# A two-layer transformer kernel: a cell's tail moved into the attention, moments one batch ahead, outputs turned in two pieces

**Profile.** One profiled execution on the slowest core, in us unless ns is written; L12 is line 12 of the kernel. 1 busy time (PEld: TensorE's weight loads), 2 busy tenths in 40 slices (PEclk: granted clock), 3 DMA queues, 4 the chain that ended last, 5 costly groups with the idle time before them and its releaser, 6 DMA issues. The chain is left out here.

```text
span 1576.3 us, 27078 instructions
## 1 busy us (share of the span) xinstructions
PE 1240.5 (79%) x9698; PEld 574.0 (36%) x9698; DVE 1188.8 (75%) x1905; ACT 644.6 (41%) x1378; POOL 882.9 (56%) x1020
## 2 busy tenths in 40 slices
PE   5959868999989998985775575544896998699996
PEld 3525433333333333333542110001232333277664
DVE  5737579999999999975774999994798776255443
ACT  3526527777777777772443010200010000044442
POOL 4626534444444444443230678888685755467776
PEclk9979969999999999996997765655898999899998
DMA  3344331111212121200000110000000200222221
GB/s 90 105 128 115 97 128 49 57 50 56 58 48 61 46 63 44 62 3 7 1 0 8 38 48 23 0 1 1 0 0 27 102 27 27 54 67 74 74 72 36
DMA packets 72722, 76.73 MB, mean 49 GB/s; under 512 B 18241, under 2 KB 62991, under 8 KB 72463
## 3 DMA queue, kind: packets, MB, share of 16 engines
q1 hardware_dynamic: 63887, 62.36, 13.9%
q0 software_dynamic: 8704, 12.64, 2.7%
HBM read 44.99 MB, written 30.48 MB: 48 GB/s over the span
## 5 line engine op out<-in xcount | busy, mean ns | idle before, releaser
L622 ACT ACTIVATE BIG<-psST 128x512 f32<-128x512 f32 (+1 forms) x768 | 361.8, 523 | 161.5 <-PE psST L583 149.2
L641 DVE TENSOR_REDUCE NM<-psS 128x2 f32<-128x1024 f32 (+3 forms) x512 | 385.9, 804 | 27.4 <-PE psS L569 27.3
L533 POOL TENSOR_SCALAR_AFFINE_SELECT BIG<-BIG 128x256 f32<-128x256 f32 x512 | 201.9, 406 | 280.4 <-ACT BIG L622 280.1
L910 POOL TENSOR_TENSOR BIG<-BIG 128x2048 f32<-128x2048 f32 x32 | 170.3, 5324 | 86.5 <-DVE BIG L1070 86.5
L1070 DVE SCALAR_TENSOR_TENSOR BIG<-BIG,relv,psA 128x1024 f32<-128x1024 f32 (+1 forms) x144 | 160.2, 1158 | 67.4 <-PE psA L1131 66.2
L596 PE MATMUL psO<-BIG 128*32 128x512 f32 (+3 forms) x2048 | 180.0, 446 | 0.3 <-POOL BIG L533 0.2
L560 PE MATMUL psS<-BIG 48*128 48x512 bf16 (+3 forms) x1024 | 152.0, 312 | 33.6 <-DVE NM L641 20.1
L583 PE MATMUL psST<-BIG 50*128 50x512 bf16 (+3 forms) x1024 | 136.9, 305 | 33.7 <-ACT BIG L622 10.1
L1141 PE MATMUL psY<-BIG,WC 128*128 128x512 f32 x256 | 133.0, 646 | 22.7 <-POOL BIG L910 19.4
L905 POOL DMA_INDIRECT sorted_id<-uo_h,pos x64 | 111.3, 1739 | 19.5 <-issue 19.5
L560 PEld LDWEIGHTS psS<-BIG 48*128 48x128 bf16 x1024 | 50.1, 94 | 162.9 <-DVE NM L641 140.5
(11 more groups left out here) (167 smaller groups left out, 2160.9 us busy)
## 6 DMA issues: line engine op xcount, KB each, us to landing
q_stack<-BIG SPq DMA_DIRECT2D x32, 192.0 KB, 2.7
k_stack<-BIG SPq DMA_DIRECT2D x32, 192.0 KB, 2.9
BIG<-q_stack SPq DMA_DIRECT2D x64, 96.0 KB
BIG<-k_stack SPq DMA_DIRECT2D x64, 96.0 KB
sorted_x<-BIG SPq DMA_DIRECT2D x8, 576.0 KB, 5.5
BIG<-sorted_x SPq DMA_DIRECT2D x72, 64.0 KB
X<-in_x SPq DMA_DIRECT2D x16, 256.0 KB, 3.5
BIG<-q_stack SPq DMA_DIRECT2D x64, 64.0 KB
```

The costliest lines, as they stand in the source:

```text
L533: ins = nc.gpsimd.affine_select(block_of, block_of, [[0, 2], [1, P]], ALU.is_ge, 0.0, base=0, channel_multiplier=-1)
L622: nc.scalar.activation(PR[:, v % PRING, ab, 0:w], psST[:, (2 * v + ab) % 3, 0:w], ACT.Exp)\
L641: ins = nc.vector.tensor_reduce(NM[:, u // GU % 2, :, hp, qb], psS[:, 2 * (u % 2):2 * (u % 2) + 2, c0:c0 + (qb + 1) * P], AX.X, ALU.max, n ...
L910: nc.gpsimd.tensor_tensor(PV[:, k % 3, 0], PV[:, k % 3, 0], PV[:, k % 3, 1], ALU.add).then_inc(pv_added, 1)
```

**Timings so far.**

| what | value |
|---|---|
| median time | 1573.54 us |
| the profiled execution's own time, its span | 1578.02 us, 1576.3 us |
| busy PE, DVE, ACT, POOL over the span | 79%, 75%, 41%, 56% |
| 0 to 60 us: PE busy, PEclk | 42.1 us, 0.97 |
| 80 to 120 us (40 us): PE busy, PEclk | 20.5 us, 0.74 |
| 120 to 715 us (595 us): PE, DVE, ACT, POOL busy | 527.6, 520.1, 408.0, 283.5 us |
| 726 to 840 us (114 us): PE, DVE, ACT, POOL busy, PEclk | 82.8, 86.3, 48.9, 35.1 us, 0.89 |
| 1185 to 1365 us (180 us): PE, DVE, POOL busy, PEclk | 154.3, 127.8, 103.2 us, 0.94 |
| L220, issue of one load of the stacks, median | 0.635 us |
| L784, L791, L793 (DVE, 128x512), mean of one | 0.692, 0.684, 0.692 us |
| L697 (POOL add), L755 (ACT tanh), L206 (POOL pow), mean of one | 1.264, 0.622, 1.017 us |
| L781, copy of the cell's product; L709, its matmuls | 0.69 us; 2.1 us |

**Computes.**

```python
# x: (16, 512, 128) float32; 16 heads of 8
x0 = layernorm(x)                                   # per row of 128
x  = x + causal_attention(x0) @ W_o.T + b_o \
       + tanh(x0 @ wo.T + c_final @ uo.T + bo)      # c_final: a gated cell scanned over the 16 batches,
                                                    # c = sigmoid(f)*c + sigmoid(i)*tanh(g), 512 rows at once
x1 = layernorm(x)
# second attention: over the batch axis (16 long), every one of 512 columns by itself
q, k, v = split(x1 @ in_proj.T + in_bias)
scores = q.k + q.rel_k[dist];  p = softmax(scores)
attn   = p.v + p.rel_v[dist];  y = attn @ out_w.T + out_b
e  = argmax(x1 @ router.T)                          # one of 8 experts for each row
x  = x + y + down[e] @ (silu(gate[e] @ x1) * (up[e] @ x1))
```

**Patch.** Four places. In block A the loads of the stacks are spread over the ends of batches 6 to 9, 12 transfers each, and the cell's last product (`c_final @ uo`) with its copy moves from the start of block C to the end of A. In block B, GpSimd adds that product to HX after unit 7 of every 24, adds the output bias to X after unit 12, and adds HX to X after unit 18; ScalarE takes the tanh of HX after unit 10. Block C loses these, keeps one addition in a batch, and runs the moments of batch b+1 ahead of the normalisation of batch b, with three instead of two `psB` buffers and double `stats1`, `mv1`, `var1`, `rstd1`; its additions by the bias on GpSimd are gone. In block D a turn is two pieces of two banks, which count in the same two semaphores as the spread products (`slot` numbers them), the addition to X is two pieces, and ScalarE copies `psY1` in two halves; the wait for the whole addition before the next step is gone.

```diff
@@ -246,12 +225,11 @@
                         for ab in range(2):
                             sp.dma_start(stack[b, ab].rearrange("t x s -> x t s"), PARTS[64 * ab:64 * ab + 64, b % 2, n])\
                               .then_inc(parts_stored[b % 2], 16)
-                    if b == 4:
+                    if 6 <= b < 10:
+                        s, half = (b - 6) // 2, (b - 6) % 2
                         sp.wait_ge(stack_clear, 1)
-                        for s in range(2):
-                            sp.wait_ge(parts_stored[s], 64)
-                            for half in range(2):
-                                load_stacks(sp, s, s, half)
+                        sp.wait_ge(parts_stored[s], 64)
+                        load_stacks(sp, s, s, half)
                 for s in range(2):
@@ -359,6 +337,8 @@
 
                     nc.vector.scalar_tensor_tensor(C2[:, :], CA[:, 0, :], 0.5, CA[:, 1, :], ALU.mult, ALU.add)\
                         .then_inc(c_ready, 1)
+                dve.wait_ge(cu_ps, 1)
+                nc.vector.tensor_copy(CU, psVH[:, :, 0:D])
@@ -434,6 +414,11 @@
                     if b + 1 < B:
                         queries_keys(b + 1)
                         values_h(b + 1)
+                pe.wait_ge(c_ready, B + 1)
+                pe.wait_ge(vh_out, B)
+                for t in range(NST):
+                    ins = nc.tensor.matmul(psVH[:, t, 0:D], C2[:, t * P:(t + 1) * P], uo_h[:, :], start=True, stop=True)
+                ins.then_inc(cu_ps, 1)
@@ -533,6 +522,15 @@
                         ins = nc.gpsimd.affine_select(block_of, block_of, [[0, 2], [1, P]], ALU.is_ge, 0.0, base=0,
                                                       channel_multiplier=-1)
                     ins.then_inc(masked, 1)
+                    if v % BU == 7:
+                        nc.gpsimd.tensor_tensor(HX[:, v // BU], HX[:, v // BU], CU, ALU.add).then_inc(h_pre, 1)
+                    if v % BU == 12:
+                        nc.gpsimd.tensor_tensor(X[:, v // BU], X[:, v // BU],
+                                                ab_row[:, :].unsqueeze(1).to_broadcast([P, NST, D]), ALU.add).then_inc(x_bias, 1)
+                    if v % BU == 18:
+                        pool.wait_ge(h_tanh, v // BU + 1)
+                        pool.wait_ge(x_bias, v // BU + 1)
+                        nc.gpsimd.tensor_tensor(X[:, v // BU], X[:, v // BU], HX[:, v // BU], ALU.add).then_inc(x_h, 1)
                     if v % BU == 4 and v >= BU and v // BU + 1 < B:
                         spread_values(v // BU + 1)
                     if v >= 11 and (v - 11) % GU == 0:
@@ -621,6 +619,9 @@
                     for ab in range(2):
                         nc.scalar.activation(PR[:, v % PRING, ab, 0:w], psST[:, (2 * v + ab) % 3, 0:w], ACT.Exp)\
                           .then_inc(exp_done, 1)
+                    if v % BU == 10:
+                        act.wait_ge(h_pre, n + 1)
+                        nc.scalar.activation(HX[:, n], HX[:, n], ACT.Tanh).then_inc(h_tanh, 1)
 
             @block.vector
@@ -731,9 +719,10 @@
                         nc.tensor.matmul(psP3[:, k, :], WP[:, k, :], flat(XT[:, n % 2]), start=True, stop=True)\
                           .then_inc(qkv_ps, 1)
                 output(0)
+                output(1)
                 for b in range(B):
-                    if b + 1 < B:
-                        output(b + 1)
+                    if b + 2 < B:
+                        output(b + 2)
                     pe.wait_ge(xs_ready, b + 1)
                     if b:
@@ -776,25 +758,33 @@
             @block.vector
             def _(dve):
                 link, at, count = linker(dve, c_dve)
-                dve.wait_ge(c_in, 16 * 5)
-                dve.wait_ge(cu_ps, 1)
-                link(nc.vector.tensor_copy(CU[:, :, :], psCU[:, :, :]))
-
-                def tanh_argument(n):
-                    nc.vector.tensor_tensor(HX[:, n], HX[:, n], CU[:, :, :], ALU.add).then_inc(hs_pre, 1)
-                tanh_argument(0)
+                def moments(b):
+                    k = b % 2
+                    dve.wait_ge(y_ps, b + 1)
+                    nc.vector.tensor_tensor(X[:, b], psB[:, b % 3], X[:, b], ALU.add).then_inc(x1_ready, 1)
+                    dve.wait_ge(x1_ready, b + 1)
+                    if b >= 2:
+                        dve.wait_ge(xs_ready, b - 1)
+                    for t in range(4):
+                        ins = nc.vector.bn_stats(stats1[:, k, t, :], X[:, b, t, :])
+                    link(ins)
+                    for t in range(4):
+                        ins = nc.vector.bn_aggr(mv1[:, k, t, :], stats1[:, k, t, :])
+                    link(ins)
+                    nc.vector.tensor_scalar(var1[:, k, :], mv1[:, k, :, 1], EPS, None, ALU.add).then_inc(var_ready, 1)
+
+                def normal(b):
+                    k = b % 2
+                    dve.wait_ge(rstd_ready, B + b + 1)
+                    for t in range(4):
+                        ins = nc.vector.tensor_scalar(HX[:, b, t, :], X[:, b, t, :], mv1[:, k, t, 0:1], rstd1[:, k, t:t + 1],
+                                                      ALU.subtract, ALU.mult)
+                    ins.then_inc(xs_ready, 1)
+                moments(0)
                 for b in range(B):
                     if b + 1 < B:
-                        tanh_argument(b + 1)
-                    dve.wait_ge(c_pool, b + 1)
-                    dve.wait_ge(y_ps, b + 1)
-                    link(nc.vector.tensor_tensor(X[:, b], psB[:, b % 2], X[:, b], ALU.add))
-                    dve.wait_ge(hs_ready, b + 1)
-                    nc.vector.tensor_tensor(X[:, b], X[:, b], HX[:, b], ALU.add).then_inc(x1_ready, 1)
-                    dve.wait_ge(x1_ready, b + 1)
-                    layer_norm(nc, link, stats, mv, rstd, var_ready, lambda: dve.wait_ge(rstd_ready, b + (B + 1)),
-                               lambda t: X[:, b, t, :], lambda t: HX[:, b, t, :]).then_inc(xs_ready, 1)
-                    dve.wait_ge(xs_ready, b + 1)
+                        moments(b + 1)
+                    normal(b)
@@ -857,6 +847,14 @@
             t0 = half * HB + r
             n = min(max((B - c - t0 + 1) // 2, 0), 4)
             return [x for x in ((0, n, t0 + c, c), (n, 4, t0 + 2 * n + c - B, c - B)) if x[0] < x[1]]
+
+        def slot(k, m):
+
+            return 4 * k + m + 2 * max(0, (k - 4) // HB)
+
+        def turn_slot(q, h):
+
+            return slot(HB * q + HB + 3, 4) + h if q < 3 else slot(NPV - 1, 4) + h
@@ -941,8 +939,10 @@
                 for q in range(4):
                     act.wait_ge(y_sum, HB * (q + 1))
                     if q >= 2:
-                        act.wait_ge(y_turned, q - 1)
-                    nc.scalar.activation(YT[:, q % 2], psY1[:, :, :], ACT.Identity, bias=bout[:, 0:1]).then_inc(y_out, 1)
+                        act.wait_ge(spread_done, turn_slot(q - 2, 1) + 1)
+                    for h in range(2):
+                        nc.scalar.activation(YT[:, q % 2, 2 * h:2 * h + 2], psY1[:, 2 * h:2 * h + 2, :], ACT.Identity,
+                                             bias=bout[:, 0:1]).then_inc(y_out, 1)
@@ -1029,9 +1029,10 @@
 
                 def added(q):
                     half, r = q // 2, q % 2
-                    dve.wait_ge(y_turned, q + 1)
-                    x = X[:, half * HB + r:half * HB + HB:2].rearrange("p b n d -> p b (n d)")
-                    nc.vector.tensor_tensor(x, psA1[:, :, :], x, ALU.add).then_inc(x2_done, 1)
+                    for h in range(2):
+                        dve.wait_ge(spread_done, turn_slot(q, h) + 1)
+                        x = X[:, half * HB + r + 4 * h:half * HB + r + 4 * h + 3:2].rearrange("p b n d -> p b (n d)")
+                        nc.vector.tensor_tensor(x, psA1[:, 2 * h:2 * h + 2, :], x, ALU.add).then_inc(pv_ready, 1)
@@ -1136,27 +1137,26 @@
                     q, cc = k // HB, k % HB
...
-                        pe.wait_ge(y_out, q)
+                        pe.wait_ge(y_out, 2 * q)
...
-                def turned(q, at):
-
-                    pe.wait_ge(y_out, q + 1)
-                    pe.wait_ge(pv_ready, at)
-                    for i in range(4):
-                        for n in range(NST):
-                            ins = nc.tensor.transpose(psA1[:, i, n * P:(n + 1) * P], YT[:, q % 2, i, n * P:(n + 1) * P],
-                                                      ident[:, :])
-                    ins.then_inc(y_turned, 1)
+                def turned(q):
+
+                    for h in range(2):
+                        pe.wait_ge(y_out, 2 * q + h + 1)
+                        pe.wait_ge(pv_ready, turn_slot(q, h) - 1)
+                        for i in range(2 * h, 2 * h + 2):
+                            for n in range(NST):
+                                ins = nc.tensor.transpose(psA1[:, i, n * P:(n + 1) * P], YT[:, q % 2, i, n * P:(n + 1) * P],
+                                                          ident[:, :])
```

(65 more changed lines are left out.)

**Estimate beforehand.** Five chained blocks, gains counting separately; A bound by TensorE except for a pause, C by VectorE. 1573.5 - 21 (A) - 28 (C) - 7 (D) + 0.5 (cell's product moved) + 4 (B) = 1522 us, range 1508 to 1541 us.

**Outcome.** Change in run time: -3.9%.

The changed kernel took 1514.45 us (median of four runs, 1502.43 to 1517.8) against 1575.72 us for the kernel before beside it (four runs, 1571.67 to 1578.57): a ratio of 0.9608, 95% interval 0.9568 to 0.9648. That is 61 us faster. The profiled execution took 1513.25 us, its span 1511.5 us.

What follows compares the result with a forecast made beforehand.

Steps and rivals of the forecast that it cites:

- block A's pause: Block A: TensorE stands still 19.5 us as stores queue behind 48 loads; spreading the loads returns nearly all, -21 us.
- the wait for GpSimd's power: Block C: VectorE waits 1.1 us a batch for GpSimd's result; the change was to remove this wait.
- the neighbour of the normalisation: Block C: GpSimd's bias addition of 1.26 us; without it beside the normalisation, that need not take 2.06 us.
- 2 us more at the head: Start of block C: moving the cell's product and its copy to block A's end saves about 2 us.
- TensorE's own pace: Block C: TensorE's 5.0 us a batch sets the pace once VectorE is shorter; 15 x 1.87 = -28 us.
- the way to a slower kernel: Block B: 48 GpSimd additions of 1.26 us hold masks and value products, costing 61 us, about 1583 us; slower 0.02.

**Why the prediction was right.**

The prediction was 1522 us, 1508 to 1541 us; the time was 1514.45 us, 7.5 us better. The main cause is block C, the stretch with the second layer norm: 35.3 of the 64.8 us between the two profiles. There VectorE's work in a batch fell below TensorE's, and a batch from 6.87 to 4.80 us. The direction held, and the sizes were near enough. Not every step held: the path by which block A's pause reached TensorE was another, and four terms were off in size. Stretch by stretch the forecast and the measured change were -18.5 and -19.3 us (A), +4 and -0.6 (B), -30 and -35.3 (C), -7 and -8.4 (D); block E, for which nothing was forecast, gave 1.2 us.

- **The main cause, block C.** I said that VectorE set the pace, and that without two additions, the wait for GpSimd's power and the neighbour of the normalisation TensorE would set it: 28 us, and 2 us more at the head. Measured: 35.3 us (128.4 to 93.1 us). The term that was mis-sized is TensorE's own pace: I took 6.87 - 1.85 = 5.0 us from the idle time before its transposes, but the wait at the loading of their weights was 2.05 us, and the pace measured is 4.80 us. 15 x 2.07 = 31 us. From the last transpose of block B to the first addition another 3.2 us went (9.8 to 6.6 us). By the profiles 2.0 of them are the cell's product and its copy, gone from there, and 1.2 the inputs of block C, which are there earlier with one load fewer.
- **What the sum hid.** I added up what VectorE loses, 3.5 us a batch, and let TensorE cap it, without asking which part was needed. With the additions, the tanh and the bias alone put back in block C it took 98.8 us, with the moments alone no longer a batch ahead 92.7 us, with both undone 122.6 us. Each takes about 2 us a batch off VectorE. The removal of the additions takes off two of them (0.60 and 0.72 us from start to next start) and the 0.95 us for which GpSimd's bias addition held up the normalisation. The order ahead takes off the wait of 1.13 us and the same 0.95 us, since the bias addition then meets other work. One is nearly enough to bring 6.64 us to TensorE's 4.80.
- **Block A.** I said that 48 loads, issued in one piece of about 30 us (it was 24.4 us, from 74.3 to 98.7), held up the stores behind them, that ScalarE waited 22.2 us for a store, and that so TensorE stood still; spread over four batches they would give back nearly all: 21 us. Measured: 19.3 us for the block, and with the loads put back alone it took 199.3 us instead of 180.2. So the burst is the cause. The path from it to TensorE is not the one I named. The load of X behind the burst, issued at 98.75 us and landed at 109.49, held VectorE for 24.64 us. From there VectorE went without a gap to the cell update that ended TensorE's wait. ScalarE's wait for the store ended only at 111.46 us, off this chain. By an estimate from these rows it would have held TensorE's next queries and keys for about 16 us (from about 96.5 to the end of ScalarE's first copies at 112.7), had the load of X come in time; no run separates the two. The sizes: the batch with the pause took 22.8 us too much (19.5 of idle, 2.75 of slow matmuls behind it, the rest small), and the change gave it back, but the spread loads cost 3.7 us in three later batches, where loads of X landed 8.2 and 8.4 us after their issue instead of about 3.4, and TensorE waited 1.6 and 1.4 us behind them. I had put that at nothing. I also charged 2.5 us for the cell's product at the end of the block. It cost nothing, since the block ends with the last stores, not with the cell: from the last cell update to the first matmul of block B 5.1 us pass with it (174.4 to 179.4 us) and 5.1 without (193.6 to 198.7 us).
- **Block B.** I said that GpSimd's additions would fit into its idle time, and charged 4 us for the tanh on ScalarE. Measured: nothing that shows (519.8 to 519.2 us; 518.2 us with both taken out of the changed kernel, in a block that takes 516.9 to 523.7 us from profile to profile). The additions were the way to a slower kernel too: if masks had been held up by their neighbours, 61 us. GpSimd's idle time before masks fell by 55 us, to 225 us, and the profile shows no instruction that waited for the additions.
- **Block D.** I said about 2 us for each of three turns and 2 us for the last, which is 8, and took 7 us into the sum. Measured: 7.7 us in the second part, which came back to 185.4 us from 177.7 with whole turns alone, and some 1 us in block E, which is 203.0 us with halves and 204.1 us without. TensorE's idle time before block E's first matmul is 7.0 us instead of 8.0, and its second group of gate matmuls takes 1.98 us instead of 2.55.

That GpSimd's bias addition held up VectorE is shown by a run: with the additions and the tanh in block C and the moments not ahead, taking only the bias addition away from there brought the normalisation from 2.06 to 1.11 us, the batch from 6.64 to 5.69 us, and block C from 122.6 to 106.8 us. The trace shows it instruction by instruction. In the slower of these two kernels, of the four instructions of one normalisation, three take 0.33 us and one 1.29 us, about as long as GpSimd's addition beside them (1.27 us). The Trainium skill, page "SBUF — State Buffer", section "Terms", entry "shared port pair", says that "the loser **fully blocks**, it doesn't share bandwidth". By that rule, one whole instruction waits rather than four being slowed a little, and this case's trace agrees.

What stays open: which of the two late transfers, the load of X or the store, would have held TensorE by itself, and how much of the pause was the late issue and how much the slow landing (10.7 us instead of about 3.5). Open too is which of the causes of the run to run scatter, 1502 to 1518 us for the changed kernel, is at work. The fastest run had a mean granted clock of 0.908 and the slowest 0.899, but a run of 1515.6 us had 0.906.

**What to carry to other kernels.**

When an engine is one or two microseconds a step over the next bound, count each removal against that gap: here either of two edits would have done, and the second bought 0 to 6 us. A blocked queue is seen by its lane: look at every transfer that was issued late behind a long run of issues, loads as well as stores, and ask which of them ends last for the engine that stands. Break the run into pieces that fit into the slack of each step: here the same traffic then cost 3.7 us instead of 22.8, and what was left came from loads that landed late. Work can move at no cost that shows onto an engine that idles in another stage, if whoever waits for it runs some units behind; look there for idle time before the very instructions that it will delay.

**What was not expected of the hardware.**

- GpSimd's addition of 128x512 beside VectorE's normalisation cost VectorE 0.95 us, all in one of four instructions (1.29 us instead of 0.34). With the moments ahead and the additions in block C it ran beside VectorE's additions instead: X + HX, both in SBUF, took 0.82 us in the median instead of 0.69, and GpSimd's own addition 1.65 us instead of 1.27.
- Two semaphore steps more on VectorE came with 0.23 us more a batch (6.87 as against 6.64 us), 0.11 us in each of two gaps; no run changed them alone.
- The DMA queues carried 158 GB/s with no pause of TensorE, and 129 GB/s with one of 19.5 us, so the load of the queues was no sign of the pause. The time to land was one: 2.9 to 3.6 us for a load of X issued after 11 us with none of the 48 just before it, 10.7 us right behind the 48 loads, 6.2 to 8.4 us behind the spread ones.
